# An embedding lookup, pairwise products and three dense layers on one Trainium2 core: a new layout step for the products, spread id rows, identity matmuls and separate banks

### What does this kernel compute?

```python
e = jnp.stack([tbl_0[ids[:, 0]], ..., tbl_26[ids[:, 26]]], axis=1)   # 512 x 27 x 128
xactions = jnp.einsum('bfd,bgd->bfg', e, e)
z = xactions[:, _TRIL_I, _TRIL_J]              # 351 pairs i > j of the 27 features
h = jnp.concatenate([z, dense_ctx], axis=1)    # 351 + 16 = 367 columns
h = jnp.maximum(h @ W_top1 + b_top1, 0.0)      # 512 wide
h = jnp.maximum(h @ W_top2 + b_top2, 0.0)      # 256 wide
y = h @ W_top3                                 # 512 x 1
```

### What does the change do?

Four things change; the lookup's arithmetic, the 60 gathers and the layers' matmuls stay.

**Loads.** The host gives each of the twelve id rows 128 times over, so that a load of a row reads 256 KB that lie one after the other, where before it read the same 2 KB for every partition. The load of row 1 is issued by ScalarE after its copy of `vocab` and not before it. SyncE issues the biases and `w3` ahead of the dense columns, `w1` and `w2`. VectorE and ScalarE wait for the biases before their first `keep_h1` and not before the first products. The zeroed part of `ET` is twice as large.

**Products and their layout.** A product is 64 columns against 54 (all 32 slots of both samples, 27 features). A quarter is now emptied by one engine: VectorE takes r = 0 and 2, ScalarE r = 1 and 3. It copies the block of sample 0 on all 128 partitions, waits for that, and copies the block of sample 1 over partitions 32 to 63 and 96 to 127. `G` has room for all four tiles. `lay(t)` moves from TensorE to VectorE: one instruction that transposes each 32x32 block of 128 x 864. The pairs then lie by feature and slot, and `pack(t)` picks them into `Z` with six strided copies, two on ScalarE (182 and 98 columns) and four on VectorE (48, 16, 8 and 12). There are 364 columns where 351 pairs are wanted; the host lays the rows of `W_top1` in the new order, with zeros for the 13 that are no pair.

**Identity matmuls.** `fill(3)` multiplies the identity by itself three times into a bank of its own, once ahead of `products(0, 0)` and once ahead of the last `third_layer`.

**Order and banks.** The last part's layers write `ps_x` in place of `ps_l`. The lists of all three compute engines are written anew from the first products on.

```diff
+            def fill(n):
+                for _ in range(n):
+                    pe.matmul(ps_fill[:, :], ident[:, :], ident[:, :], start=True, stop=True)
...
-                sp.dma_start(ids_row[:, f % ROWS, :], ids_look[f:f + 1, :].to_broadcast([P, batch])).then_inc(row_in[f % ROWS], DMA)
+                sp.dma_start(ids_row[:, f % ROWS, :], ids_look[f, :, :]).then_inc(row_in[f % ROWS], DMA)
...
-                if e >= 2:
-                    pe.wait_ge(g_dve, 2 * (e - 1))
-                    pe.wait_ge(g_act, 2 * (e - 1))
+                if e >= 2 and e % 2 == 0:
+                    pe.wait_ge(g_dve, e)
+                if e >= 2 and e % 2 == 1:
+                    pe.wait_ge(g_act, e - 1)
...
             def keep_products(t, r):
 
+                at = (t * QUARTERS + r) // 2
+                kept, bank = g_of(t, r)
                 dve.wait_ge(dots, t * QUARTERS + r + 1)
-                if r == 0 and t >= G_RING:
-                    dve.wait_ge(z_laid, t - G_RING + 1)
-                for q in range(2):
-                    dve.tensor_copy(*g_part(t, r, q)).then_inc(g_dve, 1)
+                dve.tensor_copy(kept, bank[:, 0, :, :]).then_inc(g_dve_whole, 1)
+                dve.wait_ge(g_dve_whole, at + 1)
+                dve.tensor_copy(kept[32:64, :, :], bank[32:64, 1, :, :]).then_inc(g_dve, 1)
+                dve.tensor_copy(kept[96:128, :, :], bank[96:128, 1, :, :]).then_inc(g_dve, 1)
+
+            def lay(t):
+
+                dve.wait_ge(g_dve, QUARTERS * (t + 1))
+                dve.wait_ge(g_act, QUARTERS * (t + 1))
+                if t >= RING:
+                    dve.wait_ge(z_act, 2 * (t - RING + 1))
+                    dve.wait_ge(z_dve, 4 * (t - RING + 1))
+                dve.transpose(L[:, t % RING, 0:SIDE * SLOTS], G[:, t, :, :].rearrange("j i p -> j (i p)")) \
+                   .then_inc(z_laid, 1)
+
+            def pack(t):
 
                 dve.wait_ge(z_laid, t + 1)
-                dve.tensor_copy(Z[:, t, 0:pairs], ps_i[0][:, 0:pairs]).then_inc(z_kept, 1)
+                for n in range(2, 6):
+                    dve.tensor_copy(*packed(t, n)).then_inc(z_dve, 1)
```

More of the change, by code:

```diff
@@ L1 @@
 from contextlib import ExitStack
+from itertools import accumulate
 import concourse.bass as bass
@@ L68, in build @@
     n_h2 = W_top2.shape[1]
-    pairs = pair_of(FEATURES)
+    ends = list(accumulate(len(x) for x in pairs_in_order()))
+    starts = [0, *ends[:-1]]
+    pairs = ends[-1]
     k1 = [(k, min(P, n_in - k)) for k in range(0, n_in, P)]
@@ L244, in products @@
                         last = pe.matmul(ps_g[e % 2][64 * h:64 * h + WEIGHTS, n * 2 * SIDE:(n + 1) * 2 * SIDE],
-                                         two.rearrange("d s f -> d (s f)")[:, 0:WEIGHTS], two[:, :, 1:FEATURES],
+                                         two.rearrange("d s f -> d (s f)"), two[:, :, 1:SIDE + 1],
                                          start=True, stop=True)
                 last.then_inc(dots, 1)
[L249 to L258, removed]
+            def fill(n):
+                for _ in range(n):
+                    pe.matmul(ps_fill[:, :], ident[:, :], ident[:, :], start=True, stop=True)
             def turn_z(t):
-                pe.wait_ge(z_kept, t + 1)
+                pe.wait_ge(z_dve, 4 * (t + 1))
+                pe.wait_ge(z_act, 2 * (t + 1))
                 if t == 0:
@@ L339, in _ @@
             turn(8)
+            fill(3)
             products(0, 0)
@@ L343, in _ @@
             products(0, 3)
+            turn(9)
             products(1, 0)
-            lay(0)
             products(1, 1)
+            products(1, 2)
+            products(1, 3)
             turn_z(0)
-            products(1, 2)
-            turn(9)
-            products(1, 3)
             turn(10)
-            lay(1)
-            turn_z(1)
-            first_layer(0)
             turn(11)
-            second_layer(0)
-            turn(12)
             products(2, 0)
             products(2, 1)
+            turn_z(1)
+            products(2, 2)
+            products(2, 3)
+            first_layer(0)
+            turn(12)
+            second_layer(0)
+            turn_z(2)
+            turn(13)
             third_layer(0)
[L361 to L364, removed]
             turn(14)
-            turn_z(2)
-            first_layer(1)
             turn(15)
@@ L370, in _ @@
             products(3, 1)
-            second_layer(1)
             products(3, 2)
             products(3, 3)
+            first_layer(1)
+            turn_z(3)
+            second_layer(1)
+            first_layer(2)
             third_layer(1)
-            lay(3)
-            turn_z(3)
-            first_layer(2)
             second_layer(2)
+            fill(3)
             third_layer(2)
@@ L537, in keep_products, with pack @@
             def keep_products(t, r):
+                at = (t * QUARTERS + r) // 2
+                kept, bank = g_of(t, r)
                 act.wait_ge(dots, t * QUARTERS + r + 1)
-                if r == 0 and t >= G_RING:
-                    act.wait_ge(z_laid, t - G_RING + 1)
-                for q in range(2, 4):
-                    act.copy(*g_part(t, r, q)).then_inc(g_act, 1)
+                act.copy(kept, bank[:, 0, :, :]).then_inc(g_act_whole, 1)
+                act.wait_ge(g_act_whole, at + 1)
+                act.copy(kept[32:64, :, :], bank[32:64, 1, :, :]).then_inc(g_act, 1)
+                act.copy(kept[96:128, :, :], bank[96:128, 1, :, :]).then_inc(g_act, 1)
+            def pack(t):
+                act.wait_ge(z_laid, t + 1)
+                for n in range(2):
+                    act.copy(*packed(t, n)).then_inc(z_act, 1)
             def keep_zt(t):
```

199 lines of the change are left out of this document (112 added, 87 removed).

### What did one profiled run look like?

How to read it: one execution, slowest core, us unless ns; L and a number is a source line. 1 busy time by engine, 2 the same in 40 slices (tenths; PEclk the granted TensorE clock), 3 DMA queues, 4 the chain that set the end, 5 groups by cost and what they waited for, 6 DMA issues and landing times.

```text
span 163.8 us, 2551 instructions
## 1 busy us (share of the span) xinstructions
PE 116.1 (71%) x1012; PEld 94.1 (57%) x1012; DVE 71.1 (43%) x148; ACT 63.8 (39%) x109; POOL 68.0 (42%) x67
## 2 busy tenths in 40 slices
PE   0059899999859697044223119997899978898794
PEld 0046688887737484021112019986688777797682
DVE  3587979999966735021110003543002732144011
ACT  3193788997774713200001053453122341243110
POOL 2487778887877777777777200000000000000000
PEclk9999999999996999955555555898579997799579
DMA  2956745868868931211121100000000000000000
GB/s 62 376 200 223 214 149 216 250 215 215 266 199 288 248 90 48 67 49 48 48 64 48 32 0 0 4 4 0 0 4 0 0 4 0 0 4 4 0 0 1
DMA packets 8447, 14.90 MB, mean 91 GB/s; under 512 B 3524, under 2 KB 4036, under 8 KB 8436
## 3 DMA queue, kind: packets, MB, share of 16 engines
q1 hardware_dynamic: 6228, 10.28, 19.7%
q0 software_dynamic: 1920, 3.94, 8.8%
q10 hardware_dynamic: 288, 0.52, 0.9%
HBM read 14.74 MB, written 0.00 MB: 90 GB/s over the span
## 4 chain that ended last, share of the span: by engine, by line
PE 39%; POOL 21%; another core or an unknown queue 18%; issue 7%; DMA 7%; ACT 4%; DVE 3%; ACTq 0%
POOL X L187 21%; PE ps_g L244 11%; PE ps_l L284 11%; PE ps_i L256 4%; PE ps_l L301 4%; DMA X<-in_tbl,ids_all 4%; DMA ids_all<-in_ids 3%; PE ps_x L224 2%; PE ps_l L209 2%; PE ps_l L207 2%; ACT ET L530 2%; PE ps_i L268 2%; DVE early L428 1%; PE ps_l L314 1%
## 5 line engine op out<-in xcount | busy, mean ns | idle before, releaser
L187 POOL DMA_INDIRECT X<-in_tbl,ids_all x60 | 67.2, 1119 | 22.7 <-issue 18.0
L207 PE MATMUL ps_l<-onehot,high 128*128 128x512 f32 x96 | 43.1, 448 | 28.0 <-issue 13.7
L414 DVE TENSOR_SCALAR onehot<-ids_row,vocab 128x512 fp32r<-128x512 int32 x84 | 37.1, 494 | 24.6 <-remote 12.3
L209 PE MATMUL ps_l<-onehot,low 128*128 128x512 f32 x96 | 41.1, 428 | 0.0
L207 PEld LDWEIGHTS ps_l<-onehot,high 128*128 128x128 f32 x96 | 20.0, 209 | 36.2 <-issue 28.5
L244 PE MATMUL ps_g<-ET 128*58 128x52 f32 x512 | 18.2, 236 | 7.6 <-ACT ET L530 7.0
L244 PEld LDWEIGHTS ps_g<-ET 128*58 128x58 f32 x512 | 17.1, 153 | 9.4 <-ACT ET L530 7.4
L209 PEld LDWEIGHTS ps_l<-onehot,low 128*128 128x128 f32 x96 | 20.3, 211 | 3.8
L428 DVE COPY early<-ps_g 26x208 f32<-26x208 f32 x32 | 11.6, 364 | 24.2 <-PE ps_g L244 23.3
L284 PE MATMUL ps_l<-ZT,w 128*128 128x128 f32 (+3 forms) x72 | 17.7, 431 | 1.7 <-ACT ZT L548 1.7
L524 ACT ACTIVATE onehot<-distance 128x512 fp32r<-128x512 f16 x12 | 7.6, 632 | 28.9 <-remote 20.0
(11 more groups left out here) (25 smaller groups left out, 43.5 us busy)
## 6 DMA issues: line engine op xcount, KB each, us to landing
early<-in_tbl_look SPq DMA_DIRECT2D x12, 512.0 KB, 6.8
ids_row<-in_ids_look SPq DMA_DIRECT2D x10, 256.0 KB
X<-in_tbl,ids_all POOLq DMA_INDIRECT x60
ids_row<-in_ids_look ACTq DMA_DIRECT2D x2, 256.0 KB
w<-in_W_top SPq DMA_DIRECT2D x2, 256.0 KB
w<-in_W_top SPq DMA_DIRECT2D x1, 512.0 KB
w<-in_W_top SPq DMA_DIRECT2D x1, 222.0 KB
ids_all<-in_ids SPq DMA_DIRECT2D x1, 54.0 KB, 5.1
```

What stands on the lines that cost most here:

```text
L187: pool.indirect_dma_start(out=X[:, t % 2, at, :], out_offset=None, in_=tables[f][:, :], in_offset=bass.IndirectOffsetOnAxis(ap=ids_all[:, ...
L207: pe.matmul(ps_l[f % 2][:, 0:batch], high[:, f % HIGHS, c, :], onehot[:, at % ONEHOTS, :], start=(c == 0), stop=False)
L209: pe.matmul(ps_l[f % 2][:, 0:batch], low[:, f % RING, c, :], onehot[:, at % ONEHOTS, :], start=False, stop=(c == CHUNKS - 1)).then_inc(chu ...
L414: dve.tensor_scalar(onehot[:, at % ONEHOTS, :], ids_row[:, f % ROWS, :], vocab[:, c:c + 1], None, ALU.is_equal).then_inc(onehot_ready, 1)
```

### What were the times without the change?

| | us |
|---|---|
| median of 3 runs | 164.0 |
| lowest, highest | 162.23, 165.9 |
| the profiled execution | 165.6 |
| its span, first to last instruction | 163.8 |
| PE busy | 116.1 (71%) |
| DVE busy | 71.1 (43%) |
| ACT busy | 63.8 (39%) |
| POOL busy | 68.0 (42%) |

### What happened to the run time?

New time over old: 0.896, so faster.

The changed kernel takes 148.1 us (median of four runs, 145.6 to 150.1) against 164.2 for the kernel before (162.2 to 165.9). That is 16 us less, where 12 were forecast. Executions of one kernel fall into a faster and a slower state; over the faster ones alone the ratio is 0.896, 95% interval 0.876 to 0.917, and by the two medians it is 0.902. The profiled execution took 147.6 us with a span of 145.8, against 163.8 of span before, 18.0 less. All that follows is read in that span.

What follows compares the result with a forecast made beforehand. A gather-tied stretch stays; TensorE's own work bounds the last part. Its new list saves 15.7 us, less 4 for the clock: net 11.7, so span 152.1 and 152 us; 141 to 161 holds 8 in 10, 147 without a fall.

Steps and rivals of the forecast that it cites:

- The stretch: TensorE nearly empty from about 65 to 97 us; end tied to the gathers and untouched, first product at 97.6.
- (e): Row loads and order of small loads, before 65 us: covered by the nearly empty stretch, so no gain.
- Rival A: The nearly empty stretch shrinks through sooner loads; execution 116 if wholly gone, 116 to 141 if partly; chance 0.10.
- Rival C: Loads start the stretch sooner, its end not the gathers'; up to 180; chance 0.08 slower, 0.08 about the same.
- The list: TensorE's steps from 97.6 to the end, priced one by one; last third layer 15.7 us sooner.
- wait before quarter (1, 2): In tile 1's products, TensorE waits 1.8 us for VectorE to empty the bank; the surest new wait.
- last third layer starts: Near the kernel's end: at 145.6 by the priced steps at full clock, against 161.30 before.
- emptying a quarter: Three copies in a row after a quarter of products: 1.2 us on VectorE, 1.1 on ScalarE.
- the transpose: VectorE's 128x864 transpose after each tile's products: taken as 1.0 us, upper bound 2.1.
- VectorE's four small copies: VectorE's share of `pack`, between 0.5 and 1.1 us; taken as 0.6, side by side with ScalarE's two.
- Rival B: VectorE and ScalarE become the bound through transposes, packs and three-copy emptying; 159 us; chance 0.10.
- the clock: After holes of 1.8 and 1.7 in the products, one long fall and half another: 2.7 + 1.1, about 4 us.

Runs made afterwards that it cites:

- Run 5: The kernel before with the new loads alone; 169.1 us against 169.1 for the kernel before.
- run 1: The changed kernel with the 30 gathers of tiles 2 and 3 left out; 122.9 us.
- run 4: The changed kernel without both `fill(3)`; 151.8 us.
- run 7: The changed kernel with a GpSimd memset of 512 columns after each gather; 132.9 us in one run.
- run 12: The changed kernel with every 128x864 transpose of VectorE made twice; 53.0 us from first product to end, against 50.1.
- run 8: The changed kernel, where from tile 1 on each group of gathers waits until the group before has landed; 139.6 us.
- run 3: The changed kernel with the old loads put back (broadcast rows, small loads last); 155.5 us.
- run 11: The changed kernel with the last part's layers back in the shared banks and the old layer order; 50.0 us from first product to end, against 50.1.
- run 6: The changed kernel with a GpSimd memset of 16 columns after each gather; 149.9 us.
- run 9: The changed kernel with a memset of 256 columns between gathers; 144.1 us against 163.4 for the kernel before.
- run 10: The kernel before, paced by a memset of 512 columns between gathers and nothing else; 149.1 us against 163.4 without it.

### Why was the prediction right, and where it missed?

**The stretch.** The first product was to start at 97.6, give or take 1; it starts at 95.67. Its end was tied to that of the gathers, and that held: the last starts at 88.69 in place of 90.33, the lookups' reports are in at 94.6. The missing 1.9 was priced at nothing, with the loads (e): the ids that GpSimd waits for land sooner, and its first gather starts at 4.13, not 6.13. Run 5 shows that this is no sure gain, for with the same loads the gathers lost it again on the way. The change's loads are worth between nothing and 4 us.

**Rival A** took the stretch for the loads' work. It fell: with the new loads alone (run 5) the stretch stays, and it ended with the gathers where half of them were left out, and with their pause where they were held up. Rival C, a stretch that the loads start sooner and that ends by itself, fell with runs 1 and 4, where late reports came in with an end and with a pause of GpSimd, and with run 7, where the same loads and all gathers had no stretch.

**The list.** It was right nearly to the step. Take the 1.9 of the earlier start off the times; then:

| step | forecast less 1.9 | measured |
|---|---|---|
| wait before quarter (1, 2) | 1.8 | 1.44 |
| tile 2's products start | 111.0 | 110.64 |
| part 0's first layer starts | 115.5 | 115.20 |
| tile 3's products start | 127.7 | 127.73 |
| part 1's first layer starts | 132.1 | 132.26 |
| last third layer starts | 143.7 | 143.35 |

Each price held: emptying a quarter 1.2 on VectorE (0.38, 0.38, 0.39 and the gaps) and 1.1 on ScalarE, the transpose 1.08 for 1.0, VectorE's four small copies 0.42 for 0.6. For the transpose, the Trainium skill (VectorE: DVE Perf Modes, The three transpose paths) gave, by the columns of its figure for 128x128 in bf16, an estimate of 2.1; the measurement, 1.08 for 864 float32 columns, decides for the value from the nearest row. Rival B, VectorE as the bound, falls by run 12.

**The term that failed is the clock.** The prediction took its list, 15.7 us shorter at full clock, and charged 4 us for two falls, because the new list has holes of 1.8 and 1.7 "of the kind that preceded the low stretches before". The holes came (1.44 and 1.29) and no fall did: full clock from 100.95 to the end. The list gave 15.7, the earlier start 1.9 and the steps 0.4 more, together the 18.0; the span was missed by 6.3 (152.1 forecast, 145.8 measured), 4 of it the charge. Without the charge the forecast would have been 148, and the prediction named 147 as the end of its range without a fall. That the median came within 4 is in part luck: the profiled execution before lay 1.4 above its median and the one after 0.6 below, which hides 2 of the 6.3.

Run 12 shows that the idea was not empty, for at 2.40 the same hole was followed by 3.4 us at the lower level. The rule of the Trainium skill (TensorE: Matmul & The Clock Gate, HAM oscillation) that gaps bring the clock down agrees with the empty stretch; how long a hole had to be here is read from the rows below, and 1.44 and 1.29 cost nothing. (The prediction's "slices 18 to 24" of TensorE's work are counted from 1, its "slices 17 to 24" of the clock from 0.)

**The reading under that term was wrong.** The low stretches before were not preceded by holes "of the kind". TensorE's timeline of the kernel before, the `lay` of tiles 1 and 2, and of run 7 a hole with products behind it:

```profile
111.45 1.79 PE L256 MATMUL ps_i<-ident,early 1*128 1x1 f32 x26 [0.28 <-DVE early L428]
133.77 1.79 PE L256 MATMUL ps_i<-ident,early 1*128 1x1 f32 x26 [0.86 <-DVE early L428]
84.15 3.41 PE L273 MATMUL ps_g<-ET 128*64 128x54 f32 x64 [1.96 <-DVE early L475]
```

After its stretch the kernel before has three falls (from 113.6, 137.5 and 151.1), its version with the new loads two and its paced version four, and no hole of TensorE near them is over 0.86. What these nine have in common is `lay` on TensorE, 26 small transposes with copies before and after: each begins between 0.2 us before and 1.9 us after the end of one. Three more `lay` have no fall behind them, so it is no rule. Whether the small transposes do it or the short waits around them was not separated.

The new list has no `lay`. The changed kernel has no fall there, nor have nine of its variants in their last 30 us. The falls that its variants do have begin in or just behind longer holes: 2.40 in run 12, 1.96 (the row above) and 3.58 in run 7, 1.90 and 4.93 in run 8; a hole of 1.84 in run 7 has none behind it, those of 1.44 and 1.29 have none in five executions, and the two falls of runs 3 and 4 come among products that were held up by gathers.

So the removal of the falls was a gain of the change (7.95 - 5.39, 4.57 - 2.88 and 5.17 - 2.68, 6.7 us in the three first layers), which the sum had counted in the 15.7 and then charged back in part. How much of it there is to gain varies from one execution of an old list to another: in run 5 the first layer of part 0 was at the full clock.

**Where the 18.0 comes from**, by span: 1.9 the earlier first product; 16.1 the last part, 66.2 us before and 50.1 after. Of the 16.1, 6.7 are the first layers at full clock, 7.2 the four `lay` that TensorE no longer makes (1.79 to 1.81 each in the old chain), and 1.1 the own banks (run 11). The 1.1 that is left is what the hidden ladders give beyond the new waits of 1.44 and 1.29. Only the banks have a run of their own; the other parts are differences between the two chains. `fill` is not shown to give anything.

### What carries over to other kernels?

When a rewritten list fits the old prices step by step, its sum at full clock is a good forecast; charge a fall of the clock only where a row shows one behind the same kind of work. Here holes of 1.44 in the products had none, holes of 1.90 and 1.96 had one, and the old list's small transposes had falls behind them with no hole over 0.86. A stretch in which engines wait for "remote" while another engine issues gathers is worth a test before any work on the rest: here a slower row of gathers took 17 us off (149.9 in run 6 to 132.9 in run 7, one execution each on one chip), about as much as the whole change had; pauses between small groups of them gave 10 (139.6). Then look what bounds next: at 1.65 us apart the gathers themselves end the kernel, so the next gain is fewer gathers or an earlier start of them.

### What did the runs show of the hardware?

- Indirect gathers of GpSimd issued back to back, 1.25 us apart (0.95 and 0.30), go with late reports of TensorE's finished work to ScalarE and VectorE, one wait for them being 21.0 us. At 1.58 in the mean during lookups (run 9) and at 1.65 to 1.9 (run 7) nothing was late; at 1.65 in run 10 one report was, by 2.5 us; at 1.45 beside products a report was 5.6 us late; groups of three or four with 1.75 us between them held reports for up to 3.7 us. The reports come in when GpSimd stops: 0.9 to 1.1 us into the pauses of run 8, 2.6 into that of run 4, and 5.0 after the last gather of the changed kernel (89.6, ScalarE goes on at 94.6). Products of TensorE that run beside such gathers have holes of their own, of up to 1.1 us. What unit holds them stays open.
- A 128x864 float32 transpose by 32x32 blocks takes VectorE 1.08 us from SBUF to SBUF, against 1.23 for 1024 columns of a subtraction.
- GpSimd's memset of 128x512 float32 took 0.54 us with VectorE idle or at a subtraction and 0.76 while VectorE made one-hots (run 7), and the one-hots were slower with it: 0.68 us each in place of 0.49.
- A hole of 1.44 us in TensorE's work was followed by full clock, one of 1.96 (run 7) and one of 2.40 (run 12) at the same place had 3.4 us at the lower level, from 0.4 us before to 0.5 us after the hole's end. In three kernels with runs of 26 small transposes, nine falls came within 2 us of the end of such a run with no hole over 0.86 near them.
